# Decoder layer on one core: an early step's down products later, norm moments moved into and spread over feed-forward steps

## The chip, the cores and the metric

One core of a Trainium2 chip runs the whole program. The number compared is the time of an execution on the device in microseconds (us); the median of several executions is taken. PE is TensorE, DVE is VectorE, ACT is ScalarE, POOL is GpSimd, SP is SyncE, which here only issues transfers.

## What is computed

One decoder layer in float32 on `x` of 4 batches x 512 rows x 512 columns: causal self-attention with 16 heads, then attention over a context of 256 columns, then a gated feed-forward net of 2048 hidden columns, each added to its input and normalized over the 512 columns:

```python
x = _layernorm(x + _L0_attn_ref(x, Wq, bq, Wk, bk, Wv, bv, Wo, bo))
x = _layernorm(x + _L0_xattn_ref(x, ctx_1024, Wq, bq, Wk, bk))
x = _layernorm(x + _L0_ffn_ref(x, w_gate, w_up, w_down))
# _L0_ffn_ref: (silu(x @ w_gate.T) * (x @ w_up.T)) @ w_down.T
# _layernorm:  (x - mean) / sqrt(var + 1e-05), over the last axis
```

## The kernel before, in words

**Numbers.** A product in float32 is made of three products of rounded halves (`hi*hi`, `lo*hi`, `hi*lo`, helper `three`). Whoever casts the high half (mostly ACT) is followed by a subtraction on DVE or POOL that makes the low half; PE waits for both.

**Tiles.** The result is 16 tiles of 128 rows x 512 columns, numbered n = 4 x batch + s, held in `xb[batch][:, s, :]`.

**Stages.** First a loop over time slots does self-attention; after its last scores the "chain" (`CHAINS`) lists the remaining units of PE by hand: letters are kinds of work (m: the second attention's output of one tile, u: transposes that lay out the first pair's input, a, t, e, c: other parts of the second attention), each with the PSUM bank that it fills. A unit may start when the one before it in its bank has been emptied. DVE empties an m unit in `mixed`: it adds the tile (`tensor_tensor` into `xb`) and takes the moments of the sum for the second norm, a `bn_stats` and a `bn_aggr`. For tiles 0 to 7 (batches 0 and 1) POOL's `root` and ACT's `normalized` follow in the chain; tiles 8 to 15 (batches 2 and 3) have their `root` and `normalized` in the pair steps (`ROOTS`, `NORMS`: two tiles a step in steps 2 to 5, and 3 to 6).

**Pair steps.** The feed-forward net runs over pairs of batches: steps h = 0 to 15 (`HT` = 16) for batches 0 and 1, 16 to 31 for batches 2 and 3, one step for each block of 128 hidden columns. A step has seven products in the order p1, p6, p7, p2, p5, p4, p3 (a Strassen-like scheme: sums of the operands are multiplied, DVE combines the products into gate and up halves `u2`, `u3`, ...), each of six matmuls 128x512. From step 2 on, four down products (a row block of the result: `dn` times `g`) stand between them, P0 to P3 here, placed by the table `at`: P0 behind p6, P1 behind p2, P2 behind p4, P3 behind p3 (step 16, which turns to the second pair, has its own places p7, p2, p5, p4). Step 2 is the first with down products. DVE adds each into `xb` (`add_parts`).

**Who waits for whom.** P0 of an even step h begins a new pair of hidden blocks: PE waits for `glo_done`, POOL's low half of the gated block (`pair_rest`) of step h-1, and for `dnlo_done`, DVE's low half of the down weights (`pair_rows`) of step h-1. p2 of a step waits for `gated_done`, DVE's second gated half (`gated_b`) of the step before. SP loads the weights of step h+2 (`f_raw`) when `pair_rows` of step h is done.

**Last norms.** Tiles 0 to 7 are complete after step 17; their moments (`moments2`, DVE) stand in steps 18 and 19, four tiles in each, between `add_parts(h, 2)` and `pair_rows(h)`; POOL's `last_root` in the same steps; ACT's `finished` in steps 19 and 20, four in each, between the step's second `th` and its second `pair_half`. The two batches leave before the weights of steps 23 and 24 are asked for.

Of the kernel before, what the change touches and what calls it, by code (L numbers as in the profile page):

```python
# [27 lines left out]
ST = S // P  # L28
# [6 lines left out]
HT = HID // P  # L35
# [46 lines left out]

SECOND_PAIR = [(name, half) for name in ("B11", "T2", "T3", "B21", "T1", "T4", "B22") for half in range(2)]
TURN = HT - 1
ROOTS = {h: (2 * ST + 2 * (h - 2), 2 * ST + 2 * (h - 2) + 1) for h in range(2, 2 + ST)}
NORMS = {h + 1: tiles for h, tiles in ROOTS.items()}
BEHIND = {(TURN, "p6"): (0, 1), (TURN, "p7"): (2, 3), (TURN, "p2"): (4, 5), (TURN, "p5"): (6, 7), (TURN, "p4"): (8, 9),
          (TURN, "p3"): (10, 11), (TURN + 1, "p1"): (12, 13)}

# [76 lines left out]
def program(nc, ctx, d, out):  # L166
# [53 lines left out]
    xb = [sb(f"xb{b}", [P, ST, E]) for b in range(B - 1)]  # L220
# [113 lines left out]
    def made(h, name):  # L334

        return len(ORDER) * h + ORDER.index(name) + 1
# [53 lines left out]
    def _(sp):  # L390
# [104 lines left out]
        for t in range(BEGIN, END):  # L495
# [14 lines left out]
            b, at = t // (TILES * G), t % (TILES * G)  # L510
# [21 lines left out]
                sp.dma_start(x1_dram[(B - 1) * P:B * P, :], res[:]).then_inc(x1_stored, 16)  # L532
        for h in range(4, NH):
            weights(h)
            if h == HT + 6:
                finished_rows(0)
            if h == HT + 7:
                finished_rows(1)
        for n in range(2 * ST - 1):
            b, s = B - 2 + n // ST, n % ST  # L540
# [11 lines left out]
    def _(pe):  # L552
# [266 lines left out]
        for h in range(NH - 1):  # L819
            for name in ORDER:  # L820
                product(h, name)
                for n in BEHIND.get((h, name), ()):
                    renewed(n)
                at = {"p6": 0, "p2": 1, "p4": 2, "p3": 3}
                if h == HT:
                    at = {"p7": 0, "p2": 1, "p5": 2, "p4": 3}
                if name in at:
                    for n in parts_of(h)[at[name]]:
                        beside_part(n)
        h, c = NH - 1, NH // 2 - 1  # L830
# [26 lines left out]
    def _(act):  # L857
# [105 lines left out]
        def normalized(n):  # L963
            tile = xb[n // ST][:, n % ST, :]
            act.wait_ge(lnmr_done, n + 1)
            act.activation(tile, tile, ACT.Identity, bias=veps2[0][:, n % (2 * ST), :], scale=rstd2[0][:, n % (2 * ST), :]).then_inc(ln_done[0], 1)

        def finished(n):
            tile = xb[2 * (n // (2 * ST)) + n // ST % 2][:, n % ST, :]
            act.wait_ge(nmr2_done, n + 1)  # L970
            act.activation(tile, tile, ACT.Identity, bias=nmr2[:, n % (2 * ST):n % (2 * ST) + 1],
                           scale=rstd2[1][:, n % (2 * ST), :]).then_inc(tile_done, 1)
# [34 lines left out]
        def pair_step(h):  # L1007
            act.wait_ge(product_done, made(h, "p1"))
            if h:
                act.wait_ge(gate_a_done, h)  # L1010
            act.copy(p1[:], pair_bank(h, "p1")).then_inc(p1_moved, 1)
            if h == TURN + 1:
                for n in (12, 13):
                    renewed(n)
            if 0 < h < NH - 1:
                basic_operands(h + 1)
            if h == TURN:
                for n in (0, 1, 2, 3):
                    renewed(n)
            if 0 < h < NH - 1:  # L1020
                summed_operands(h + 1)
            if h == TURN:
                for n in (4, 5):
                    renewed(n)
            act.wait_ge(gate_a_done, h + 1)
            if h:
                act.wait_ge(gate_read, twice(h - 1, 1))
            act.activation(th[:], pair_bank(h, "p2"), ACT.Tanh, scale=0.5).then_inc(th_done, 1)
            if h == TURN:
                for n in (6, 7):  # L1030
                    renewed(n)
            if h >= 2:
                pair_rows(h)
            if h == TURN:
                for n in (8, 9):
                    renewed(n)
            if h in NORMS:
                for n in NORMS[h]:
                    normalized(n)
            pair_half(h, 0)  # L1040
            if h == TURN:
                for n in (10, 11):
                    renewed(n)
            act.wait_ge(gate_b_done, h + 1)
            act.wait_ge(gate_read, twice(h, 0))
            act.activation(th[:], pair_bank(h, "p3"), ACT.Tanh, scale=0.5).then_inc(th_done, 1)
            if h in (HT + 3, HT + 4):
                for s in range(ST):
                    finished(ST * (h - HT - 3) + s)
            pair_half(h, 1)  # L1050

        for u in range(2):
# [7 lines left out]
        for t in range(BEGIN, END):  # L1060
# [23 lines left out]
            b, at = t // (TILES * G), t % (TILES * G)  # L1084
# [33 lines left out]
    def _(dve):  # L1118
# [135 lines left out]
        def mixed(n):  # L1254
            tile = xb[n // ST][:, n % ST, :]
            full(dve, ("m", n))
            dve.wait_ge(x1_in[n // ST], 16)
            dve.tensor_tensor(tile, over[PLACE["m", n][0]], tile, ALU.add).then_inc(z2_done[0], 1)
            dve.wait_ge(z2_done[0], n + 1)
            at = n % (2 * ST)  # L1260
            if n >= 2 * ST:
                dve.wait_ge(ln_done[0], at + 1)
            dve.bn_stats(stats2[0][:, at, :], tile).then_inc(stats2_done[0], 1)
            dve.wait_ge(stats2_done[0], n + 1)
            dve.bn_aggr(mv2[0][:, at, :], stats2[0][:, at, :]).then_inc(mv2_done[0], 1)

        def moments2(n):

            at = n % (2 * ST)
            if n >= 2 * ST:  # L1270
                dve.wait_ge(z2_done[1], at + 1)
                dve.wait_ge(tile_done, 2 * ST)
            else:
                dve.wait_ge(part_added, 2 * ST * (HT // 2 - 1) + n + 1)
            dve.bn_stats(stats2[1][:, at, :], xb[2 * (n // (2 * ST)) + n // ST % 2][:, n % ST, :]).then_inc(stats2_done[1], 1)
            dve.wait_ge(stats2_done[1], n + 1)
            dve.bn_aggr(mv2[1][:, at, :], stats2[1][:, at, :]).then_inc(mv2_done[1], 1)
# [28 lines left out]
        def pair_step(h):  # L1306
# [51 lines left out]
            dve.scalar_tensor_tensor(gated[:], half[:], 0.5, pair_bank(h, "p4"), ALU.mult, ALU.mult).then_inc(gated_done, 1)  # L1358
            if h != TURN + 1:
                add_parts(h, 2)  # L1360
            if h in (HT + 2, HT + 3):
                for s in range(ST):
                    moments2(ST * (h - HT - 2) + s)
            if h >= 2:
                pair_rows(h)
            dve.wait_ge(product_done, made(h, "p3"))
# [82 lines left out]
        s, at = ST - 1, 2 * ST - 1  # L1449
# [7 lines left out]
    def _(pool):  # L1457
# [175 lines left out]
        for t in range(BEGIN, END):  # L1633
# [13 lines left out]
            b, at = t // (TILES * G), t % (TILES * G)  # L1647
# [25 lines left out]
        for h in range(NH):  # L1673
            if h == 0:
                weight_sums(2)
            elif h < NH - 1:
                if h > 1:
                    weight_sums(h + 1)
                operands(h + 1)
            if h == TURN:  # L1680
                next_sums(3)
            pair_rest(h, 0)
            if h in ROOTS:
                for n in ROOTS[h]:
                    root(n)
            if TURN - 3 <= h < TURN:
                next_sums(h - TURN + 3)
            if h in (HT + 2, HT + 3):
                for s in range(ST):
                    last_root(ST * (h - HT - 2) + s)  # L1690
        pair_rest(NH - 1, 1)
        for n in range(2 * ST):
            last_root(2 * ST + n)
# [52 lines left out]
```

## Time and profile before

| what | us |
|---|---|
| median of 3 runs | 973.81 (972.51 to 975.72) |
| the profiled execution's own time | 973.03 |
| its span, first to last instruction | 971.2 |
| outside the span (973.03 - 971.2) | 1.8 |
| PE busy | 929.9 |
| DVE busy | 728.6 |
| POOL busy | 598.1 |
| ACT busy | 514.4 |

The span reads as three parts: self-attention and the first part of the chain to about 440 us, the rest of the chain to 474 us, and the 32 pair steps from 474 us to the tail at about 950 us. In most pair steps from step 3 on PE has eleven products of 1.36 us in a row (seven and four), 14.96 us. A matmul's end is modelled and overlaps the next one's start, so what PE loses at a wait is read best from starts: two neighbouring groups of two matmuls start 0.45 us apart when nothing holds them.

### The profile page before, as it was taken

Reading aid. Unit: us, or ns where it says so; the run is one execution under the profiler, and the core shown is the slowest. Engines: PE = TensorE matmul, PEld = TensorE weight load, DVE = VectorE, ACT = ScalarE, POOL = GpSimd, SP = SyncE. Lnnn points to the kernel's source line nnn. Section 1 sums busy time; section 2 is a strip of 40 time slices with the busy share of each in tenths; the row PEclk is TensorE's granted clock in tenths of the full one; section 3 lists DMA queues with packets and bytes.
Section 4 is the critical chain, followed back from the end, with each engine's and each line's share of the span. In section 5 each row is a group of like instructions: output and inputs, shape, how many; then the busy total and the mean of one; then the engine's idle time right before and its main releaser. Section 6 shows DMA issues by size and latency. Waiting matters only on the chain.

```text
span 971.2 us, 16196 instructions
## 1 busy us (share of the span) xinstructions
PE 929.9 (96%) x5272; PEld 756.6 (78%) x5272; DVE 728.6 (75%) x1589; ACT 514.4 (53%) x1150; POOL 598.1 (62%) x645
## 2 busy tenths in 40 slices
PE   7888999999999978999999999999999999999997
PEld 5666888888887856887778888888878788888885
DVE  5667778778877876779776777777877877767777
ACT  4577777777877776566244433333534263333333
POOL 2467746745865546457468766667846776665644
PEclk9999999999999999999999999999999999999999
DMA  6976666965867770012101201111011023111112
GB/s 222 255 198 169 181 175 170 258 169 141 223 182 200 200 251 1 23 59 103 57 0 66 65 33 66 49 51 65 33 43 56 33 109 109 39 60 65 33 33 87
DMA packets 40883, 105.20 MB, mean 108 GB/s; under 512 B 4960, under 2 KB 5344, under 8 KB 38752
## 3 DMA queue, kind: packets, MB, share of 16 engines
q1 hardware_dynamic: 40800, 104.16, 36.5%
q8 instruction: 44, 0.72, 0.3%
q14 instruction: 39, 0.32, 0.1%
HBM read 78.98 MB, written 25.17 MB: 107 GB/s over the span
## 4 chain that ended last, share of the span: by engine, by line
PE 76%; DVE 8%; ACT 5%; POOL 5%; issue 3%; DMA 3%; SPq 0%; POOLq 0%; DVEq 0%; ACTq 0%
PE pd L711 26%; PE pj L659 15%; PE pj L711 10%; PE pg L711 5%; PE pu L711 5%; PE pv L702 4%; PE ps L674 4%; PE pa L687 2%; PE pb L687 2%; POOL raw L1461 1%; PE pc L687 1%; ACT e L945 1%; DMA qk_scratch<-raw 1%; POOL raw L1466 1%; POOL raw L1470 1%
## 5 line engine op out<-in xcount | busy, mean ns | idle before, releaser
L901 ACT ACTIVATE prob<-prob,nmax 128x512 f32<-128x512 f32 (+3 forms) x256 | 143.8, 562 | 72.9 <-DVE nmax L1165 71.9
L1165 DVE CUSTOM_DVE_ANT_0 prob<-ps,mask 128x512 f32<-128x512 f32 (+3 forms) x256 | 124.1, 487 | 71.9 <-PE ps L674 66.3
L674 PE MATMUL ps<-ks,qs 128*128 128x256 f32 (+2 forms) x256 | 104.9, 412 | 7.1 <-DVE nmax L1165 5.4
L1628 POOL TENSOR_TENSOR g_lo<-gated,g_hi 128x512 fp32r<-128x512 f32 x32 | 49.5, 1548 | 95.3 <-ACT g_hi L1005 95.3
L1298 DVE TENSOR_TENSOR xb<-pd,xb 128x512 f32<-128x512 f32 x116 | 79.4, 685 | 27.4 <-PE pd L711 27.4
L1461 POOL TENSOR_TENSOR raw<-raw,cos 128x512 f32<-128x512 f32 x32 | 42.3, 1322 | 90.6 <-DVE pj L1147 75.1
L1621 POOL TENSOR_TENSOR wop_lo<-wsum,wop_hi 128x512 fp32r<-128x512 f32 x64 | 81.7, 1300 | 1.3 <-ACT wop_hi L990 1.3
L1005 ACT CAST g_hi<-gated 128x512 fp32r<-128x512 f32 x32 | 19.9, 622 | 111.7 <-DVE gated L1358 111.7
L711 PE MATMUL pd<-dn_hi,g_hi 128*128 128x512 f32 x244 | 75.6, 391 | 2.4 <-POOL g_lo L1628 1.1
L711 PE MATMUL pd<-dn_hi,g_lo 128*128 128x512 f32 x244 | 75.1, 389 | 0.0
L711 PE MATMUL pd<-dn_lo,g_hi 128*128 128x512 f32 x244 | 75.1, 389 | 0.0
L990 ACT CAST wop_hi<-wsum 128x1024 fp32r<-128x1024 f32 x32 | 33.8, 1055 | 63.8 <-POOL wsum L1606 63.8
L1601 POOL TENSOR_TENSOR wsum<-f_raw 128x256 f32<-128x256 f32 x32 | 23.7, 742 | 66.5 <-DMA f_raw<-in_w_ffn 66.3
L674 PEld LDWEIGHTS ps<-ks,qs 128*128 128x128 f32 x256 | 48.8, 191 | 17.7 <-DVE nmax L1165 7.9
L659 PE MATMUL pj<-xT_hi,w_hi 128*128 128x512 f32 x128 | 51.9, 405 | 5.1 <-ACT xT_hi L871 5.1
L711 PEld LDWEIGHTS pd<-dn_hi,g_hi 128*128 128x128 f32 x244 | 45.5, 188 | 13.1 <-issue 2.1
L1470 POOL TENSOR_TENSOR raw<-raw,qk_hi 128x512 fp32r<-128x512 f32 x32 | 42.4, 1324 | 18.9 <-ACT qk_hi L895 18.9
L711 PEld LDWEIGHTS pd<-dn_hi,g_lo 128*128 128x128 f32 x244 | 45.8, 188 | 9.6
L711 PEld LDWEIGHTS pd<-dn_lo,g_hi 128*128 128x128 f32 x244 | 45.8, 188 | 9.5
L659 PE MATMUL pj<-xT_hi,w_lo 128*128 128x512 f32 x128 | 51.6, 403 | 1.4 <-DVE w_lo L1122 1.4
L659 PE MATMUL pj<-xT_lo,w_hi 128*128 128x512 f32 x128 | 51.5, 402 | 0.6 <-POOL xT_lo L1485 0.6
L687 PE MATMUL pb<-ident,prob 128*128 128x128 f32 x256 | 49.1, 274 | 0.1
(525 smaller groups left out, 2814.4 us busy)
## 6 DMA issues: line engine op xcount, KB each, us to landing
f_raw<-in_w_ffn SPq DMA_DIRECT2D x32, 768.0 KB, 4.2
qs<-qk_scratch SPq DMA_DIRECT2D x64, 256.0 KB, 4.9
ks<-qk_scratch SPq DMA_DIRECT2D x60, 256.0 KB, 7.4
qk_scratch<-qk_hi SPq DMA_DIRECT2D x32, 256.0 KB, 2.1
qk_scratch<-raw SPq DMA_DIRECT2D x32, 256.0 KB, 2.5
res<-in_x SPq DMA_DIRECT2D x4, 1024.0 KB, 5.3
x_scratch<-res SPq DMA_DIRECT2D x4, 1024.0 KB, 6.1
xb<-x_scratch SPq DMA_DIRECT2D x4, 1024.0 KB, 5.9
```

The lines of the kernel that those rows point to most:

```text
L659: mm = pe.matmul(over[at], *pairs[i], start=i == 0, stop=i == len(pairs) - 1)
L674: pe.matmul(ps[:, t % 2, 0:w], qs[n % 2][:, r, s * P:(s + 1) * P], ks[n % 2][:, r, 0:w], start=True, stop=True).then_inc(s_done, 1)
L687: mm = pe.transpose(dst[:, c:c + P], prob[:, t % PROBS, k * P:(k + 1) * P], ident[:])
L702: mm = pe.matmul(pv[D * r:D * r + D, s * P:(s + count) * P], vg[n // G % 2][:, k, c:c + D], pT[:, r, at * P:(at + count) * P], start=(k == ...
L711: mm = pe.matmul(dst, stationary(k)[a], moving(k)[c], start=(first and part == 0 and k == 0), stop=(final and part == 2 and k == n - 1))
L901: act.activation(prob[:, t % PROBS, 0:w], prob[:, t % PROBS, 0:w], ACT.Exp, bias=nmax[:, n % 2, i:i + 1], scale=-1.0, accum_out=rsum[:, n ...
L1165: dve.tensor_tensor_reduce(prob[:, t % PROBS, 0:w], ps[:, t % 2, 0:w], mask[:, S - w:S], -D ** -0.5, 3e38, ALU.add, ALU.min, accum_out=nma ...
L1298: dve.tensor_tensor(tile, pd[:, 2 + n % 2, :], tile, ALU.add).then_inc(part_added, 1)
L1461: pool.tensor_tensor(raw[:, u, :], raw[:, u, :], cos[:], ALU.mult).then_inc(cos_done, 1)
L1470: pool.tensor_tensor(raw[:, u, :].bitcast(F32R), raw[:, u, :], qk_hi[:, u, :].bitcast(F32), ALU.subtract).then_inc(qklo_done, 1)
L1621: pool.tensor_tensor(lo[:, 3 + k:5 + k, :], wsum[:, k:k + 2, :], hi[:, 3 + k:5 + k, :], ALU.subtract).then_inc(woplo_done, 1)
L1628: pool.tensor_tensor(lo, (gated, gated_b)[b][:], hi.bitcast(F32), ALU.subtract).then_inc((glo_done, glo_b_done)[b], 1)
```

## The change

Three edits. (1) In step 2 the down products use the places of step 16: P0 behind p7 and not p6, P2 behind p5 and not p4, P3 behind p4 and not p3. (2) The moments of tiles 8 to 15 leave `mixed` in the chain; a new `moments_mixed` takes one tile a step in steps 2 to 9 on DVE, behind `add_parts(h, 2)` and ahead of `pair_rows(h)`; `root` goes with it, `normalized` is a step later: one tile a step, steps 3 to 10. (3) The moments of the last norms of tiles 0 to 7 take two tiles a step in steps 18 to 21 and not four in 18 and 19; `last_root` goes with them; `finished` takes two tiles a step in steps 19 to 22 and stands ahead of the step's first `pair_half`; the two batches leave two steps later.

```diff
--- before.py
+++ after.py
@@ -82,8 +82,9 @@
 
 SECOND_PAIR = [(name, half) for name in ("B11", "T2", "T3", "B21", "T1", "T4", "B22") for half in range(2)]
 TURN = HT - 1
-ROOTS = {h: (2 * ST + 2 * (h - 2), 2 * ST + 2 * (h - 2) + 1) for h in range(2, 2 + ST)}
-NORMS = {h + 1: tiles for h, tiles in ROOTS.items()}
+MOMENTS = {h: 2 * ST + h - 2 for h in range(2, 2 + 2 * ST)}
+LAST_MOMENTS = {HT + 2 + n // 2: (n, n + 1) for n in range(0, 2 * ST, 2)}
+FINISHED = {h + 1: tiles for h, tiles in LAST_MOMENTS.items()}
 BEHIND = {(TURN, "p6"): (0, 1), (TURN, "p7"): (2, 3), (TURN, "p2"): (4, 5), (TURN, "p5"): (6, 7), (TURN, "p4"): (8, 9),
           (TURN, "p3"): (10, 11), (TURN + 1, "p1"): (12, 13)}
 
@@ -532,9 +533,9 @@
                 sp.dma_start(x1_dram[(B - 1) * P:B * P, :], res[:]).then_inc(x1_stored, 16)
         for h in range(4, NH):
             weights(h)
-            if h == HT + 6:
+            if h == HT + 8:
                 finished_rows(0)
-            if h == HT + 7:
+            if h == HT + 9:
                 finished_rows(1)
         for n in range(2 * ST - 1):
             b, s = B - 2 + n // ST, n % ST
@@ -822,7 +823,7 @@
                 for n in BEHIND.get((h, name), ()):
                     renewed(n)
                 at = {"p6": 0, "p2": 1, "p4": 2, "p3": 3}
-                if h == HT:
+                if h in (2, HT):
                     at = {"p7": 0, "p2": 1, "p5": 2, "p4": 3}
                 if name in at:
                     for n in parts_of(h)[at[name]]:
@@ -1034,9 +1035,10 @@
             if h == TURN:
                 for n in (8, 9):
                     renewed(n)
-            if h in NORMS:
-                for n in NORMS[h]:
-                    normalized(n)
+            if h - 1 in MOMENTS:
+                normalized(MOMENTS[h - 1])
+            for n in FINISHED.get(h, ()):
+                finished(n)
             pair_half(h, 0)
             if h == TURN:
                 for n in (10, 11):
@@ -1044,9 +1046,6 @@
             act.wait_ge(gate_b_done, h + 1)
             act.wait_ge(gate_read, twice(h, 0))
             act.activation(th[:], pair_bank(h, "p3"), ACT.Tanh, scale=0.5).then_inc(th_done, 1)
-            if h in (HT + 3, HT + 4):
-                for s in range(ST):
-                    finished(ST * (h - HT - 3) + s)
             pair_half(h, 1)
 
         for u in range(2):
@@ -1256,8 +1255,13 @@
             full(dve, ("m", n))
             dve.wait_ge(x1_in[n // ST], 16)
             dve.tensor_tensor(tile, over[PLACE["m", n][0]], tile, ALU.add).then_inc(z2_done[0], 1)
+            if n < 2 * ST:
+                moments_mixed(n)
+
+        def moments_mixed(n):
+
+            tile, at = xb[n // ST][:, n % ST, :], n % (2 * ST)
             dve.wait_ge(z2_done[0], n + 1)
-            at = n % (2 * ST)
             if n >= 2 * ST:
                 dve.wait_ge(ln_done[0], at + 1)
             dve.bn_stats(stats2[0][:, at, :], tile).then_inc(stats2_done[0], 1)
@@ -1358,9 +1362,10 @@
             dve.scalar_tensor_tensor(gated[:], half[:], 0.5, pair_bank(h, "p4"), ALU.mult, ALU.mult).then_inc(gated_done, 1)
             if h != TURN + 1:
                 add_parts(h, 2)
-            if h in (HT + 2, HT + 3):
-                for s in range(ST):
-                    moments2(ST * (h - HT - 2) + s)
+            if h in MOMENTS:
+                moments_mixed(MOMENTS[h])
+            for n in LAST_MOMENTS.get(h, ()):
+                moments2(n)
             if h >= 2:
                 pair_rows(h)
             dve.wait_ge(product_done, made(h, "p3"))
@@ -1680,14 +1685,12 @@
             if h == TURN:
                 next_sums(3)
             pair_rest(h, 0)
-            if h in ROOTS:
-                for n in ROOTS[h]:
-                    root(n)
+            if h in MOMENTS:
+                root(MOMENTS[h])
             if TURN - 3 <= h < TURN:
                 next_sums(h - TURN + 3)
-            if h in (HT + 2, HT + 3):
-                for s in range(ST):
-                    last_root(ST * (h - HT - 2) + s)
+            for n in LAST_MOMENTS.get(h, ()):
+                last_root(n)
         pair_rest(NH - 1, 1)
         for n in range(2 * ST):
             last_root(2 * ST + n)
```

What the order of instructions becomes, at three places. First PE in step 2, from the end of p6 to the start of p2 (`t12T` is p6's, `t34T` p7's, `x2T` p2's, `dn` a down product's operand). Before:

```order
L711 MATMUL pj<-t12T_lo,wop_hi 128x512 x2
L711 MATMUL pd<-dn_hi,g_hi 128x512 x2
L711 MATMUL pd<-dn_hi,g_lo 128x512 x2
L711 MATMUL pd<-dn_lo,g_hi 128x512 x2
L711 MATMUL pd<-t34T_hi,wop_hi 128x512 x2
L711 MATMUL pd<-t34T_hi,wop_lo 128x512 x2
L711 MATMUL pd<-t34T_lo,wop_hi 128x512 x2
L711 MATMUL pd<-x2T_hi,wop_hi 128x512 x2
```

Now:

```order
L712 MATMUL pj<-t12T_lo,wop_hi 128x512 x2
L712 MATMUL pd<-t34T_hi,wop_hi 128x512 x2
L712 MATMUL pd<-t34T_hi,wop_lo 128x512 x2
L712 MATMUL pd<-t34T_lo,wop_hi 128x512 x2
L712 MATMUL pd<-dn_hi,g_hi 128x512 x2
L712 MATMUL pd<-dn_hi,g_lo 128x512 x2
L712 MATMUL pd<-dn_lo,g_hi 128x512 x2
L712 MATMUL pd<-x2T_hi,wop_hi 128x512 x2
```

P0 has changed places with p7.

Second DVE in the chain, around the tile of unit m10 (`xb2<-pj`), up to the low half that empties bank pv (`t12T_lo<-pv`). Before:

```order
L1283 TENSOR_TENSOR dn_lo0<-f_raw0,dn_hi0 128x512
L1258 TENSOR_TENSOR xb2<-pj,xb2 128x512
L1263 BN_STATS stats2<-xb2 128x6
L1265 BN_AGGR mv2<-stats2 128x2
L1283 TENSOR_TENSOR dn_lo0<-f_raw1,dn_hi0 128x512
L1245 TENSOR_TENSOR x3T_lo<-pj,x3T_hi 128x2x256
L1245 TENSOR_TENSOR t12T_lo<-pv,t12T_hi 128x4x128
```

Now:

```order
L1287 TENSOR_TENSOR dn_lo0<-f_raw0,dn_hi0 128x512
L1257 TENSOR_TENSOR xb2<-pj,xb2 128x512
L1287 TENSOR_TENSOR dn_lo0<-f_raw1,dn_hi0 128x512
L1244 TENSOR_TENSOR x3T_lo<-pj,x3T_hi 128x2x256
L1244 TENSOR_TENSOR t12T_lo<-pv,t12T_hi 128x4x128
```

The two moments are gone; the same is so behind each of the other seven `mixed` of batches 2 and 3.

Third DVE in step 2, behind the first gated half. Before:

```order
L1358 SCALAR_TENSOR_TENSOR gated<-half,pu 128x512
L1298 TENSOR_TENSOR xb<-pd,xb 128x512
L1283 TENSOR_TENSOR dn_lo<-f_raw,dn_hi 128x512
L1368 TENSOR_TENSOR pj<-pj,u 128x512
L1298 TENSOR_TENSOR xb<-pd,xb 128x512
```

Now:

```order
L1362 SCALAR_TENSOR_TENSOR gated<-half,pu 128x512
L1302 TENSOR_TENSOR xb<-pd,xb 128x512
L1267 BN_STATS stats<-xb 128x6
L1269 BN_AGGR mv<-stats 128x2
L1287 TENSOR_TENSOR dn_lo<-f_raw,dn_hi 128x512
L1373 TENSOR_TENSOR pj<-pj,u 128x512
L1302 TENSOR_TENSOR xb<-pd,xb 128x512
```

One tile's moments stand ahead of `dn_lo`; steps 3 to 9 read the same. In step 19 there were four such pairs at this place, and now there are two.

## Rows read from the trace of the kernel before

**Rows 1.** The page, busy microseconds, share of the span and instructions of each engine.
```profile
PE 929.9 (96%) x5272; PEld 756.6 (78%) x5272; DVE 728.6 (75%) x1589; ACT 514.4 (53%) x1150; POOL 598.1 (62%) x645
```

**Rows 2.** PE's waits in the whole span: total us, times, longest us.
```profile
PE pv L657 <- DVE t12T_lo L1245: 2.0, 2, 1.2
PE pd L711 <- POOL g_lo L1628: 1.1, 1, 1.1
PE pd L711 <- issue: 1.0, 1, 1.0
```

**Rows 3.** Timeline of PE in step 2: start us, us, engine, line, operation, [idle before].
```profile
495.77 0.61 PE L711 MATMUL pj<-t12T_lo,wop_hi 128*128 128x512 f32 x2
497.48 0.73 PE L711 MATMUL pd<-dn_hi,g_hi 128*128 128x512 f32 x2 [1.09 <-POOL g_lo L1628]
498.97 0.62 PE L711 MATMUL pd<-t34T_hi,wop_hi 128*128 128x512 f32 x2
```

**Rows 4.** Timeline of POOL, the same stretch.
```profile
491.50 2.56 POOL L1621 TENSOR_TENSOR wop_lo<-wsum,wop_hi 128x512 fp32r<-128x512 f32 x2
496.16 1.27 POOL L1628 TENSOR_TENSOR g_lo<-gated,g_hi 128x512 fp32r<-128x512 f32 x1 [2.10 <-ACT g_hi L1005]
```

**Rows 5.** Timeline of PE at the start of step 20.
```profile
775.25 0.61 PE L711 MATMUL pj<-t12T_lo,wop_hi 128*128 128x512 f32 x2
776.82 0.70 PE L711 MATMUL pd<-dn_hi,g_hi 128*128 128x512 f32 x2 [0.95 <-issue]
778.28 0.62 PE L711 MATMUL pd<-t34T_hi,wop_hi 128*128 128x512 f32 x2
```

**Rows 6.** Timeline of DVE in step 19.
```profile
772.86 0.68 DVE L1275 BATCH_NORM_STATS2 stats<-xb 128x6 f32<-128x512 f32 x1
...
776.06 0.66 DVE L1283 TENSOR_TENSOR dn_lo<-f_raw,dn_hi 128x512 fp32r<-128x512 f32 x1
```

**Rows 7.** Timeline of PE at the end of the chain of units.
```profile
447.77 0.66 PE L657 MATMUL pj<-ident,e 128*128 128x128 f32 x4 [0.75 <-DVE xb L1258]
449.66 0.66 PE L657 MATMUL pv<-ident,e 128*128 128x128 f32 x4 [1.23 <-DVE t12T_lo L1245]
...
461.68 0.60 PE L657 MATMUL pc<-ident,t_odd 128*128 128x128 f32 x4
463.08 0.66 PE L657 MATMUL pv<-ident,t_odd 128*128 128x128 f32 x4 [0.80 <-DVE t12T_lo L1245]
```

**Rows 8.** Timeline of DVE, the same stretch.
```profile
448.48 0.18 DVE L1265 BATCH_NORM_AGGREGATE mv<-stats 128x2 f32<-128x6 f32 x1
448.91 0.69 DVE L1245 TENSOR_TENSOR t12T_lo<-pv,t12T_hi 128x512 fp32r<-128x512 f32 x1 [0.25 <-ACT t34T_hi L956]
...
459.80 0.69 DVE L1263 BATCH_NORM_STATS2 stats<-xb 128x6 f32<-128x512 f32 x1
460.53 0.18 DVE L1265 BATCH_NORM_AGGREGATE mv<-stats 128x2 f32<-128x6 f32 x1
...
462.35 0.68 DVE L1245 TENSOR_TENSOR t12T_lo<-pv,t12T_hi 128x512 fp32r<-128x512 f32 x1
```

**Rows 9.** Timeline of ACT, the same stretch.
```profile
447.73 0.58 ACT L956 CAST t12T_hi<-pv 128x512 fp32r<-128x512 f32 x1
```

**Rows 10.** Timelines of DVE, POOL and PE, end of step 3, start of step 4.
```profile
523.30 0.68 DVE L1283 TENSOR_TENSOR dn_lo<-f_raw,dn_hi 128x512 fp32r<-128x512 f32 x1
526.33 0.69 DVE L1380 SCALAR_TENSOR_TENSOR gated_b<-half,pu 128x512 f32<-128x512 f32 x1
523.52 1.62 POOL L1628 TENSOR_TENSOR g_lo<-gated,g_hi 128x512 fp32r<-128x512 f32 x1 [2.25 <-ACT g_hi L1005]
527.53 0.62 PE L711 MATMUL pd<-dn_hi,g_hi 128*128 128x512 f32 x2
530.25 0.62 PE L711 MATMUL pu<-x2T_hi,wop_hi 128*128 128x512 f32 x2
```

**Rows 11.** Timelines of DVE (end of step 18) and PE (step 19).
```profile
762.37 0.69 DVE L1380 SCALAR_TENSOR_TENSOR gated_b<-half,pd 128x512 f32<-128x512 f32 x1
763.47 0.62 PE L711 MATMUL pd<-x2T_hi,wop_hi 128*128 128x512 f32 x2
```

## The prediction, made before the changed kernel ran

> **What bounds the kernel now.** I read the page first: PE is busy for 929.9 of 971.2 us [rows 1], so a gain must come out of the some 40 us in which PE stands, and only where PE itself is what everybody else follows. Then the list of PE's waits [rows 2]; the reader is to see in it three entries that touch lines of the diff: the low half `t12T_lo` from DVE (2.0 us in two waits, the chain), the low half `g_lo` from POOL (1.1 us, one wait) and a wait of 1.0 us without a name. Then the timelines around each: the first down product of step 2 [rows 3], the first down product of step 20 [rows 5], and two transposes into bank pv near the end of the chain [rows 7]. Last, an ordinary step, for what spare time the waits there have [rows 10]. From 463.5 us to the tail PE stands only at step 2, at step 20 and around the turn between the pairs (steps 15 and 16), which the change leaves as it is. So every microsecond that PE gains at one of these places should reach the end.
>
> **Part 1, step 2.** P0 wants `g_lo` of step 1, which POOL writes from 496.16 to 497.43 [rows 4]; PE stands until 497.48. From the last pair of p6 at 495.77 to the first pair of p7 at 498.97 are 3.20 us [rows 3]; without a wait these are four pairs of 0.45 us, as two whole products, twelve matmuls or six pairs, take 530.25 - 527.53 = 2.72 us, 0.453 us a pair [rows 10]. So the loss is 3.20 - 1.81 = 1.39 us. With p7 first, PE has work of 1.36 us from 496.23 on: p7's operands (`wop_lo`, POOL) were ready at 491.50 + 2.56 = 494.06 [rows 4]. P0 then starts at 496.23 + 1.36 = 497.59, some 0.16 us after `g_lo`. That is thin, but POOL, ACT and DVE reach `g_lo` of step 1 through work that all starts from PE's own products of steps 0 and 1, so the margin moves with PE. P2 and P3 go ahead of p4 and p3; they wait for DVE's additions of P0 and P1, which come two products earlier than they are asked for. I take 1.39 us; the ends are 0 (the margin fails by more than 1.5 us) and 1.39.
>
> **Part 2, the last norms.** In step 19 DVE does four pairs of moments between 772.86 and 776.06, 0.80 us a tile, and only then `dn_lo`, which ends at 776.06 + 0.66 = 776.72 [rows 6]. PE's first down product of step 20 starts at 776.82 [rows 5]: the nameless wait is for `dn_lo`. From 775.25 to 778.28 are 3.03 us against 1.81: a loss of 1.22 us. With two tiles in place of four, `dn_lo` of step 19 ends 1.60 us sooner, by 775.1, before P0's turn at 775.70, and step 18 hands on 1.60 us less delay besides. The two tiles that go into steps 20 and 21 each must fit there: in an ordinary odd step `dn_lo` is done at 523.98 and wanted at 527.53, 3.55 us to spare; `gated_b` is done at 527.02 and p2 wants it at 530.25, 3.23 to spare; `g_lo` ends at 525.14, 2.39 to spare [rows 10]. Two tiles take 1.60 of the first two. Step 18 with its four tiles shows the same from the other side: `gated_b` ended at 763.06, just 0.41 us before p2 at 763.47 [rows 11], and PE did not stand. `finished` on ACT moves ahead of a cast that waits for DVE anyway, and off the path from `gated_b` to the next step. The outputs leave two steps later, 100 us before the end. I take 1.22 us; the ends are 0 and 1.22.
>
> **Part 3, the chain.** DVE has no gap from 448.91 to 463 us, and PE waits for it twice: for the `t12T_lo` at 462.35, which empties pv for the transposes at 463.08 (idle 0.80), and for the one at 448.91 (idle 1.23) [rows 7, 8]. The pair of moments takes 0.83 us here (459.80 to 460.63, the end of the pair by its pitch) and two such pairs, of m9 and m10, lie between 448.91 and 462.35. Without them DVE is 1.65 us ahead, more than PE's 0.80. Idle time is counted from modelled ends; by the starts of the transposes (0.43 us for four) it is nearer 1.0. I take 0.9, ends 0 and 1.0. At the first wait the moments of m8 end at 448.66; ACT's half was ready at 447.73 + 0.58 = 448.31 [rows 9]. Without moments DVE could start as early as 448.35 or so, and not at 448.91. Why it started only 0.25 us after the pair, no row shows; so 0 to 0.55 us, and I take 0.3, about the middle. The moments of m11 to m15 stand beside matmuls that PE does without a wait: nothing.
>
> **What part 3 puts into the pair steps.** Eight pairs, one in each of steps 2 to 9, 0.80 us of DVE; 0.80 of 3.55 and of 3.23 us spare [rows 10], hidden. In step 2 PE comes 1.39 us sooner and DVE only partly; there the spare time of `gated_b` is 3.23 - 1.39 - 0.80 = 1.0 us, still above nothing, and step 3 restores it, as DVE waits for PE in every step. POOL's root and ACT's `normalized` become one tile a step and not two: less in steps 2 to 6, more to step 10, in engines that are 62% and 53% busy [rows 1]. Nothing needs these tiles before step 12.
>
> A rule can be held against this. In step 3 POOL's `g_lo` takes 1.62 us and overlaps `dn_lo` [rows 10], where it took 1.27 in step 1 [rows 4]. The Trainium skill, "SBUF — State Buffer", section on who interferes with whom, says that a DVE instruction with two SBUF inputs and a GpSimd one that reads SBUF exclude each other, and whichever starts first holds the port to its end. The longer row agrees with that. By this rule `dn_lo`, pushed back by 0.80 us, would start inside `g_lo` and wait for it, up to one `g_lo` or 1.3 us, and `g_lo` itself would be the shorter one. By rows alone, a step with one pair then uses 0.80 + 1.3 = 2.1 of 3.55 us, and one with two pairs 1.60 + 1.3 = 2.9 of 3.23 us: hidden still, but in steps 18 to 21 only just. It stays out of the sum and is the mechanism of the slower rival.
>
> **Sum.** 1.39 + 1.22 + 0.9 + 0.3 = 3.8 us. The profiled execution took 973.03 (span 971.2), 0.8 below the median of 973.81. From the median 3.8 less is 970.0 us, 0.39% faster; from the profiled execution it would be 969.2.
>
> **Rivals.** (a) One of the three gains does not come. Either p7 ahead of P0 only moves the wait, since `g_lo` then comes later too (lost 1.39: 971.4), or the chain's wait passes from DVE to ACT or to the transposes' own inputs (lost 1.2: 971.2), or `dn_lo` of step 19 is still late (lost 1.22: 971.2). For it: the margin of 0.16 us, and DVE at its limit for 14 us of the chain. Against it: each wait has one named cause, and the cause is cut by more than the wait. (b) Two fail, or small new waits appear in the pair steps: 972 to 973.3. (c) The change does not pay and costs: in steps 2 to 9 `dn_lo` or `gated_b` comes too late. The place is P0 of an even step and p2 of any; the point is where the pair and what it collides with take more than 3.23 us in a step. Then a pair lies on the path in full, 8 x 0.80 = 6.4 us, less 3.8: 976.4 us. Against it: four pairs, 3.2 us, left PE without a wait in step 18. (d) More than forecast: the first wait of the chain goes for its whole 0.55 and DVE's lead removes more around the turn: 968.7 to 969.5.
>
> **How the numbers follow.** Forecast 0.60; (a) 0.24; (b) 0.06; (c) 0.05; (d) 0.05. The range 968.7 to 972.4 holds the forecast, (a), (d) and the near part of (b), and the 0.8 us by which runs of one kernel differ. About 0.3% of the time, 2.9 us, is what a measurement of this kernel tells from no change: 970.9 is the border. Faster by more: (d), nearly all of the forecast and a fifth of (a), 0.65. Within: 0.29. Slower: (c) and a little for what I don't see, 0.06.
>
> **What would show it.** In the changed profile PE should have no idle before P0 of step 2 and P0 of step 20, and none before the transposes into pv near 461 us; the transposes near 449 us should wait under 1.2 us; the steps 3 to 14 and 18 to 30 should all take 14.96 us. p1 of step 0 should start near 473.3 and not 474.47, p1 of step 3 near 507.2 and not 509.85. If any even step from 4 to 10 shows idle time of PE before its first down product, or any p2 does, the spare times were read wrongly.

## The result, and the profile after

The changed kernel takes **969.17 us** (median of 7 executions, 968.34 to 970.74) where the kernel before, beside it, takes 973.40 (972.01 to 975.72): a ratio of 0.9953, 95% interval 0.9941 to 0.9964. Forecast were 970.0 us and a range of 968.7 to 972.4. The profiled execution took 968.91 us, its span is 967.1 in place of 971.2.

The page's busy line after the change, to be held against [rows 1]:

```profile
PE 929.7 (96%) x5272; PEld 756.2 (78%) x5272; DVE 733.9 (76%) x1589; ACT 514.9 (53%) x1150; POOL 598.2 (62%) x645
```

PE does the same work in a span that is 4.1 us shorter. DVE, which has the same 1589 instructions, is busy 5.3 us longer; that is no new work, as the section on the prediction shows. Of the list of PE's waits, the two entries of the kernel before that named `g_lo` and "issue" ahead of bank pd [rows 2] are gone, and `t12T_lo` has gone from 2.0 us in two waits to one wait:

```profile
PE pj L658 <- DVE xb L1257: 0.7, 1, 0.7
PE pv L658 <- DVE t12T_lo L1244: 0.7, 1, 0.7
```

**Step 2**, against [rows 3, 4]. First PE's timeline (start, us, engine, line, operation), then POOL's:

```profile
495.65 0.61 PE L712 MATMUL pd<-t34T_lo,wop_hi 128*128 128x512 f32 x2
496.10 0.66 PE L712 MATMUL pd<-dn_hi,g_hi 128*128 128x512 f32 x2
...
497.51 0.62 PE L712 MATMUL pd<-x2T_hi,wop_hi 128*128 128x512 f32 x2
```

```profile
494.68 1.29 POOL L1633 TENSOR_TENSOR g_lo<-gated,g_hi 128x512 fp32r<-128x512 f32 x1 [2.11 <-ACT g_hi L1006]
```

p7 stands ahead of P0 now. `g_lo` ends at 495.97, and P0 begins 0.13 us later without a wait. Steps 0 to 2 take 507.03 - 472.98 = 34.05 us (the starts of p1 of steps 0 and 3), where they took 35.38: 1.33 us.

**Step 20**, against [rows 5, 6]; PE, then DVE in step 19:

```profile
772.39 0.61 PE L712 MATMUL pj<-t12T_lo,wop_hi 128*128 128x512 f32 x2
772.85 0.62 PE L712 MATMUL pd<-dn_hi,g_hi 128*128 128x512 f32 x2
```

```profile
769.44 0.66 DVE L1279 BATCH_NORM_STATS2 stats<-xb 128x6 f32<-128x512 f32 x1
770.13 0.18 DVE L1281 BATCH_NORM_AGGREGATE mv<-stats 128x2 f32<-128x6 f32 x1
770.23 0.66 DVE L1287 TENSOR_TENSOR dn_lo<-f_raw,dn_hi 128x512 fp32r<-128x512 f32 x1
```

Behind the second pair of moments `dn_lo` is done at 770.89, 1.96 us before P0. The step takes 785.09 - 770.13 = 14.96 us, as its neighbours do, in place of 16.19: 1.23 us.

**The chain**, PE, against [rows 7]:

```profile
447.66 0.66 PE L658 MATMUL pj<-ident,e 128*128 128x128 f32 x4 [0.74 <-DVE xb L1257]
449.06 0.66 PE L658 MATMUL pv<-ident,e 128*128 128x128 f32 x4 [0.74 <-DVE t12T_lo L1244]
...
461.15 0.63 PE L658 MATMUL pc<-ident,t_odd 128*128 128x128 f32 x4
461.61 0.60 PE L658 MATMUL pv<-ident,t_odd 128*128 128x128 f32 x4
```

The wait near 461 us is gone, the one near 449 us is 0.74 us in place of 1.23. A stretch that repeats well from one execution to the next is the one from the second of the four transposes `pa<-ident,xb` near 390 us to step 0: 84.40 us before, 83.00 after, so the chain gives 1.40. With 1.33 and 1.23 that makes 3.96 of the 4.00 us by which the work from 390 us to the last matmul is shorter; the rest, 0.04, is in steps 15 and 16, the turn between the pairs.

### The profile page after: what moved, and what is told of

It reads as the page before. It is cut to its first block, busy times and chain, and to the rows that moved or that the text cites. A ratio compares the mean times of both kernels' runs of the same rounds, so it can differ in the third digit from the quotient of the medians.

```text
span 967.1 us, 16196 instructions
## 1 busy us (share of the span) xinstructions
PE 929.7 (96%) x5272; PEld 756.2 (78%) x5272; DVE 733.9 (76%) x1589; ACT 514.9 (53%) x1150; POOL 598.2 (62%) x645
## 4 chain that ended last, share of the span: by engine, by line
PE 77%; DVE 6%; POOL 6%; ACT 5%; DMA 3%; issue 3%; SPq 0%; POOLq 0%; DVEq 0%; ACTq 0%
PE pd L712 27%; PE pj L660 14%; PE pj L712 10%; PE pg L712 5%; PE pu L712 5%; PE pv L703 3%; PE ps L675 3%; PE pa L688 2%; PE pb L688 2%; POOL raw L1466 1%; POOL raw L1475 1%; PE pc L688 1%; ACT e L946 1%; POOL raw L1471 1%; DMA qk_scratch<-raw 1%
## 5 line engine op out<-in xcount | busy, mean ns | idle before, releaser
L1633 POOL TENSOR_TENSOR g_lo<-gated,g_hi 128x512 fp32r<-128x512 f32 x32 | 46.3, 1448 | 79.7 <-ACT g_hi L1006 79.7
```

Source lines behind the costliest of these rows:

```text
L1633: pool.tensor_tensor(lo, (gated, gated_b)[b][:], hi.bitcast(F32), ALU.subtract).then_inc((glo_done, glo_b_done)[b], 1)
```

## Experiments

The stretch from 390 us to step 0 is called the chain below: 84.40 us before, 83.00 in the changed kernel. Some expectations count it from 379.5 or 380 us, so their absolute figures (91.0, 93.54) are longer than these. Where nothing else is said, the lengths of steps are differences of the starts of p1. The edits are shown shortened. e4 to e7 ran once each (972.76, 969.10, 968.85 and 972.65 us, where the kernel before beside them took 975.25); only their traces are used.

**Each edit alone, on the kernel before.**

```
 e1:  -if h == HT:             +if h in (2, HT):        # places of the down products
```

> Only the first edit, on the kernel before: in step 2 the down products stand at p7, p2, p5, p4. Theory (three waits that have nothing to do with each other): step 2 alone gains what it gained in the full change, 1.33 us from the start of step 0 to the start of step 3 (35.38 us before, 34.05 after); the chain and step 20 stay (step 0 starts at 474.47, step 20 takes 16.19 us). Median 1.33 below the kernel before, ratio 0.9986. Rival (the edits help each other: the margin of 0.13 us that g_lo had at P0 in the changed kernel comes from DVE's lead after the chain): without the moved moments g_lo comes some tenths later against PE, a part of the wait stays, and steps 0 to 2 take 34.3 us or more.

```
 e2:  mixed(n): moments only for n < 8;  pair_step: if h in MOMENTS: moments_mixed(MOMENTS[h])
      root and normalized one tile a step; the rest as before
```

> Only the second edit, on the kernel before: the moments of tiles 8 to 15 go from the chain into steps 2 to 9, one a step. Theory: step 0 starts 1.49 us sooner, at 472.98, as in the full change; in step 2 P0 still waits for g_lo of step 1, so steps 0 to 2 still take 35.4 us, and step 20 takes 16.2. Ratio 0.9985. Rival (the one moment in step 2 and the two waits are not independent): P0 of step 2 waits longer or shorter by some tenths, since dn_lo and POOL's root now stand in other places; steps 0 to 2 then take 34.6 or 36.2 us, 0.8 either way, one pair of moments.

```
 e3:  LAST_MOMENTS: two tiles a step in steps 18 to 21, FINISHED one step later, outputs at HT + 8, HT + 9
```

> Only the third edit, on the kernel before: moments of tiles 0 to 7 by two a step in steps 18 to 21, finished rows in steps 19 to 22, outputs two steps later. Theory: step 20 takes 14.96 us in place of 16.19, all else stays: 1.23 us less, ratio 0.9987; dn_lo of steps 18 to 21 is ready 1.96 us ahead of P0 and gated_b 2.0 ahead of p2, as in the changed kernel. Rival (finished rows ahead of pair_half, or outputs that leave two steps later, cost a wait elsewhere that the full change hides): 0.3 us or less of gain.

Each gave what it gave in the full change. e1: ratio 0.9989 (0.9978 to 1.0001), steps 0 to 2 take 34.07 us, the chain 84.35. e2: 0.9977 (0.9966 to 0.9989), chain 83.00, steps 0 to 2 35.44. e3: 0.9991 (0.9979 to 1.0002), step 20 14.96, chain 84.41, steps 0 to 2 35.40. The three ratios multiplied are 0.9957, beside 0.9953. With so little in each, the interval of e1 or e3 alone reaches no change; the steps in the trace decide, and they agree with the first theory to 0.05 us. Where an expectation names an absolute start of step 0, it missed by up to 2.1 us (475.25, 475.05 and 474.96), since executions differ by that much before 390 us; more on this at the end. PE at P0 of step 2, first e1, where the moved moments are not there to help, then e2, where P0 still stands behind p6:

```profile
497.92 0.62 PE L711 MATMUL pd<-t34T_lo,wop_hi 128*128 128x512 f32 x2
498.37 0.65 PE L711 MATMUL pd<-dn_hi,g_hi 128*128 128x512 f32 x2
```

```profile
496.36 0.61 PE L712 MATMUL pj<-t12T_lo,wop_hi 128*128 128x512 f32 x2
498.08 0.74 PE L712 MATMUL pd<-dn_hi,g_hi 128*128 128x512 f32 x2 [1.10 <-POOL g_lo L1633]
```

In e1 `g_lo` (POOL, 496.95 + 1.29 = 498.24) is again 0.13 us ahead of P0: the margin has nothing to do with the chain, as it moves with PE.

**What in the chain makes the waits.** Moments put back at tile 8's place, or at those of tiles 9 and 10, or at all but tile 8's:

```
 e4:  -if n < 2 * ST:   +if n < 2 * ST + 1:    moments_mixed(n)          # and none in step 2
 e5:  +if n in (9, 10): moments_mixed(n - 1)                             # and none in steps 2, 3
 e9:  +if n > 8:        moments_mixed(n - 1)                             # and only tile 15's in step 9
```

> The changed kernel, with the moments of tile 8 back in the chain and none in step 2. Theory (DVE's queue set the first wait): the transposes near 449 us are 0.60 us later again and the later one near 461 us is not, so the chain from 379.5 us to the start of step 0 is 0.60 longer than in the changed kernel (93.54 there). Rival (the prediction's middle, ACT's half or the transposes set a part of it): 0.3 us or less comes back.

> The changed kernel, with two pairs of moments back in the chain where those of tiles 9 and 10 stood (they are of tiles 8 and 9 now), and none in steps 2 and 3. In the changed kernel DVE has t12T_lo for the transposes near 461 us done at 460.08 and PE starts on them at 461.61: 1.53 us to spare. Theory one (only the moments count): two pairs are 1.66 us, so PE waits 0.1 to 0.2 us. Theory two (the moments also push dn_lo onto POOL's work: in the kernel before the two dn_lo here took 0.95 and 1.20 us, in the changed one 0.77 and 0.68, 0.70 us between them): DVE is 2.35 us later, and the whole 0.87 us comes back. The wait near 449 us stays gone in both. Chain from 379.5 to step 0: 93.7 or 94.4 us.

> The changed kernel, with seven of the eight pairs of moments back in the chain, each one tile later (at tile 9's place stand those of tile 8, and so on), so that only the pair behind tile 8's addition is gone from it; the last tile's stands in step 9. Theory (from the run with two pairs back, which lost nothing): the pair at tile 8 alone sets both waits, because without it DVE is 0.6 us ahead of POOL and the two dn_lo miss POOL's work; the chain is as short as in the changed kernel (no wait over 0.2 us for the transposes near 461 us, the one near 449 us 0.74), and the time is that of the changed kernel, ratio 0.9953 to the kernel before. Theory of the prediction (each pair counts on its own): the 0.87 us near 461 us comes back, ratio 0.9962; the later pairs cost nothing in either.

e4: the wait near 449 us is 1.23 us again, the transposes there come 0.49 later than in the changed kernel (0.60 was expected), and the chain is 83.37, 0.37 longer. The later wait stays gone. e5: chain 83.07; the two pairs cost next to nothing, a little under theory one's 0.1 to 0.2 us, and the 0.87 us of theory two did not come back. e9: seven of eight pairs stand in the chain, it takes 83.06 us, and the ratio is 0.9959 (0.9944 to 0.9974). So to take away one pair, the one behind tile 8's addition, takes both waits away. For the wait near 461 us that pair is not alone the cause, as it stood in e4 and that wait stayed gone: tile 8's pair and the later ones make it together. How they do is read from four timelines. The kernel before, DVE and then POOL:

```profile
458.21 0.95 DVE L1283 TENSOR_TENSOR dn_lo<-f_raw,dn_hi 128x512 fp32r<-128x512 f32 x1
...
460.63 1.20 DVE L1283 TENSOR_TENSOR dn_lo<-f_raw,dn_hi 128x512 fp32r<-128x512 f32 x1
```

```profile
457.88 0.74 POOL L1570 TENSOR_TENSOR t_odd<-xb 128x256 f32<-128x256 f32 x1
...
460.55 0.74 POOL L1601 TENSOR_TENSOR wsum<-f_raw 128x256 f32<-128x256 f32 x1
```

And e9, DVE and then POOL:

```profile
458.54 0.68 DVE L1289 TENSOR_TENSOR dn_lo<-f_raw,dn_hi 128x512 fp32r<-128x512 f32 x1
...
460.56 0.66 DVE L1289 TENSOR_TENSOR dn_lo<-f_raw,dn_hi 128x512 fp32r<-128x512 f32 x1
```

```profile
458.61 1.21 POOL L1577 TENSOR_TENSOR t_odd<-xb 128x256 f32<-128x256 f32 x1
...
460.60 1.22 POOL L1581 TENSOR_TENSOR t_odd<-t_odd,xb 128x256 f32<-128x256 f32 x1
```

(`t_odd` are sums of blocks of the pair steps' input, `wsum` sums of blocks of the weights.) In the kernel before, both `dn_lo` begin inside an instruction of POOL (0.33 and 0.08 us after its start) and end 0.54 us after POOL's end. In e9 both begin 0.07 and 0.04 us ahead of POOL's, take the usual 0.68 and 0.66 us, and it is POOL's that last 1.2. With the pair at tile 8, DVE comes 0.33 + 0.07 = 0.40 us later against POOL's `t_odd` and loses 0.95 + 1.20 - 0.68 - 0.66 = 0.81 us more here; without it DVE is early enough for the two other pairs. From e5 the reserve is read: with these two pairs `t12T_lo` was done at 461.26, PE took it at 461.32, so 0.06 us are left and 0.81 more make a wait. No run delays DVE by anything other than moments; that tile 8's pair acts by the delay alone is read from the timelines.

**dn_lo ahead of the moments.**

```
 e6:  +pair_rows(h)  (moments of step h)  -pair_rows(h)
```

> The changed kernel, with dn_lo ahead of the moments in each step and not behind them. Theory (dn_lo and POOL's g_lo get in each other's way, and the one that starts first goes through): in steps 3 to 9 dn_lo takes 0.68 us again and not 1.24, g_lo 1.62 and not 1.30; dn_lo is ready 3.55 us before P0 and not 2.17, g_lo 2.40 and not 2.72, gated_b 3.23 - 0.80 = 2.43 before p2 and not 2.21. Rival (the longer dn_lo comes from the moments themselves, which it follows on DVE): it is 0.68, but g_lo stays at 1.30. The time: no change, within 0.3 us of the changed kernel from step 0 on.

DVE and POOL in step 6 of the changed kernel, where the moments come first:

```profile
565.36 0.68 DVE L1267 BATCH_NORM_STATS2 stats<-xb 128x6 f32<-128x512 f32 x1
566.07 0.18 DVE L1269 BATCH_NORM_AGGREGATE mv<-stats 128x2 f32<-128x6 f32 x1
566.17 1.24 DVE L1287 TENSOR_TENSOR dn_lo<-f_raw,dn_hi 128x512 fp32r<-128x512 f32 x1
```

```profile
565.57 1.30 POOL L1633 TENSOR_TENSOR g_lo<-gated,g_hi 128x512 fp32r<-128x512 f32 x1 [1.03 <-ACT g_hi L1006]
```

and in e6:

```profile
565.29 0.68 DVE L1287 TENSOR_TENSOR dn_lo<-f_raw,dn_hi 128x512 fp32r<-128x512 f32 x1
```

```profile
565.50 1.62 POOL L1633 TENSOR_TENSOR g_lo<-gated,g_hi 128x512 fp32r<-128x512 f32 x1 [1.89 <-ACT g_hi L1006]
```

The first theory holds: whichever of the two begins first goes through, and the other lasts longer. `dn_lo` is ready 3.55 us before P0 and `g_lo` 2.40, as expected; `gated_b` 2.77 before p2, where 2.43 was expected, as DVE has an idle gap of 0.42 us in that step of the kernel before, and it took up a part of the pair. The chain (82.97) and the steps are those of the changed kernel: all of this is hidden.

**How many pairs a step holds.** The extra moments are written to slots that nothing reads before they are used anew.

```
 e7:  +for _ in range((h - 2) // 2): spare(MOMENTS[h])      # bn_stats and bn_aggr once more each
```

> The changed kernel, with pairs of moments repeated: 1 extra pair in steps 4 and 5, 2 in steps 6 and 7, 3 in steps 8 and 9, each ahead of the step's own (the extra results are used by nothing). One pair leaves dn_lo 2.17 us before P0 and gated_b 2.21 before p2. Theory (spare time goes by 0.80 us a pair and PE waits when it is gone): 1.4 left in steps 4 and 5, 0.6 in 6 and 7, and in 8 and 9 four pairs need 0.2 us more than there is, or nothing, as step 18 of the kernel before held four pairs with 0.37 to spare and its step 19, the second in a row, fell short by 1.2. So steps 5 to 8 take 14.96 us, and steps 9 and 10 together lose 0 to 1.4 us. Rival (c) of the prediction: a pair that is repeated lies on the path from the second on, so steps 5 to 10 lose 0.8 us for each extra pair, some 9 us.

Steps 5 to 8 take 14.96 us, with one extra pair (`dn_lo` 1.6 to 1.8 us ahead of P0) and with two (0.96, then 0.38). With four pairs in each of steps 8 and 9, steps 9 and 10 take 16.09 and 16.39 us, 1.13 and 1.43 too many: 2.56 us where at most 1.4 were expected, far from the rival's 9. DVE and PE, the end of step 8 and of step 9:

```profile
603.66 0.69 DVE L1398 SCALAR_TENSOR_TENSOR gated_b<-half,pg 128x512 f32<-128x512 f32 x1
```

```profile
604.40 0.73 PE L713 MATMUL pg<-x2T_hi,wop_hi 128*128 128x512 f32 x2 [0.83 <-DVE gated_b L1398]
...
618.05 0.70 PE L713 MATMUL pd<-dn_hi,g_hi 128*128 128x512 f32 x2 [1.11 <-issue]
```

After the first full step it is `gated_b` that is late, after the second `dn_lo` (the wait has no name in the row, as in step 20 of the kernel before). Between the two, a step that ends with little to spare hands its delay to the next: 0.96 us to spare became 0.38 with the same three pairs.

**What is left in the chain.** In the changed kernel ACT does two casts of weights ahead of `t12T_hi`, for which DVE and then PE stand:

```profile
446.81 0.60 ACT L985 CAST wop_hi<-f_raw 128x512 fp32r<-128x512 f32 x1
447.32 0.40 ACT L986 CAST wop_hi<-f_raw 128x256 fp32r<-128x256 f32 x1
447.63 0.58 ACT L957 CAST t12T_hi<-pv 128x512 fp32r<-128x512 f32 x1
```

```
 e8:   -SPLIT_W1 = ENDS["m", 8] - 3    +SPLIT_W1 = ENDS["u", 5] + 1
 e10:  as e8, and the moments of tile 7 behind pair_input(5) on DVE, its root inside operands(0) on POOL,
       its normalized row one slot ahead of SPLIT_DN[0] on ACT
```

> The changed kernel, with ACT's first two casts of step 0's weights (wop_hi, 446.81 to 447.7) put behind the casts t12T_hi and t34T_hi of the chain. In the changed kernel DVE stands 0.71 us for ACT's t12T_hi before its t12T_lo at 448.31, and PE waits 0.74 us behind that. Theory (ACT's order has become the bound there): DVE goes on at 447.6, PE's transposes near 449 us wait 0.1 us, and step 0 starts 0.6 us sooner against the chain's start. Rival (POOL, which gets its wop_hi later, becomes late with its sums t_even, done 0.3 us before PE wants them): half of it or nothing.

> As the run before, and the moments of tile 7, which stand ahead of the maxima of the last two energies on DVE (442.94 to 443.76), come after the half t34T_lo near 449 us, with POOL's root and ACT's normalized row moved behind them. Theory: the maxima, the exponentials, the scales and tile 8's addition come 0.8 us sooner, so PE's wait of 0.74 us at 447.66 for that addition goes too; step 0 starts 0.6 + 0.7 = 1.3 us sooner than in the changed kernel, ratio 0.994 to the kernel before. Rival (the place is full: DVE has no idle time from 448.3 to 460.7, and the pair of 0.83 us put there brings back the wait near 461 us, for which 0.0 to 1.5 us are to spare): 0.5 us sooner or less.

e8 gains 0.80 us at the transposes near 449 us and has given all but 0.06 of it back by step 0, most of it 9 us later; its chain takes 82.94, ratio 0.9968 (0.9957 to 0.9979), no better than the changed kernel. The rival had it. PE in e8:

```profile
449.77 0.66 PE L658 MATMUL pv<-ident,e 128*128 128x128 f32 x4
...
458.76 0.63 PE L658 MATMUL pv<-ident,t_even 128*128 128x128 f32 x4 [0.43 <-POOL t_even L1579]
```

POOL had its sums of `t_even` ready 0.34 us ahead of PE in the changed kernel (457.13 against 457.47); with PE sooner and POOL not, they are late. In e10 everything from the maxima on is sooner, POOL's input too: ACT's cast of the sums of weights, for which POOL stands, begins at 448.71 in place of 450.49, in an execution that is 0.24 us ahead at 390 us. The chain takes 81.46 us, 1.54 less than the changed kernel's, and the wait near 461 us doesn't come back. The ratio, 0.995 (0.9934 to 0.9966), couldn't tell it from the changed kernel, so both ran once more in the same rounds.

> The changed kernel once more, timed on the same chip and in the same rounds as the run that follows. Expected: its own steps as before, 91.0 us from the first product of the chain after 380 us to step 0, 34.05 for steps 0 to 2, 14.96 for step 20; ratio to the kernel before 0.9953 within 0.0012.

> The kernel with ACT's casts and tile 7's moments moved, beside the changed kernel. Expected from its trace: the chain to step 0 is 1.5 us shorter than the changed kernel's, everything after it the same, so the ratio to the kernel before is 0.9953 - 0.0015 = 0.9938. Rival (the 1.5 us is something of the one profiled execution): ratio as the changed kernel's, and a chain of 91.0 us.

f1: 969.52 us, ratio 0.9943 (0.9923 to 0.9963), chain 82.99, steps 0 to 2 34.07, step 20 14.96. f2: **967.64 us**, ratio 0.9924 (0.9906 to 0.9941), chain 81.36. Counted from the product `ps<-c_lo,p_hi` near 383 us, to which the expected 91.0 fits, f1 takes 91.00 us to step 0 and f2 89.35. So this version is faster than both kernels by its trace, 1.5 and 1.6 us below the changed one in two executions; the medians of f1 and f2 differ by 1.88 us, though their intervals overlap. PE in f2:

```profile
448.12 0.66 PE L658 MATMUL pj<-ident,e 128*128 128x128 f32 x4 [0.20 <-DVE xb L1257]
448.72 0.66 PE L658 MATMUL pv<-ident,e 128*128 128x128 f32 x4
...
461.46 0.60 PE L658 MATMUL pv<-ident,t_odd 128*128 128x128 f32 x4
```

## Why the prediction was right, and where it wasn't

**Part 1, step 2: right, but for one margin behind it.** Forecast 1.39 us, measured 1.33 (e1: 1.31). The margin of `g_lo` was taken as 0.16 us and is 0.13, and it moves with PE, as argued. `gated_b` was to have 1.0 us to spare in step 2; it had 1.28. That step 3 restores the spare time was too quick: it had 1.77, and step 4 the full 2.21.

**Part 2, the last norms: right.** Forecast 1.22, measured 1.23 in the full change and alone.

**Part 3, the chain: the place right, both sizes near, half of the cause of the larger one missed.** Forecast 0.3 + 0.9, measured 1.40. e4 parts it: tile 8's pair alone costs 0.37 at the end of the chain (0.49 by the transposes' starts), inside the 0 to 0.55 that were given, and the seven later pairs cost 84.40 - 83.37 = 1.03 while tile 8's stands, a little above the 0 to 1.0. The step that failed is "two such pairs, of m9 and m10, lie between 448.91 and 462.35. Without them DVE is 1.65 us ahead, more than PE's 0.80", as far as it makes these pairs the whole cause. To take them away is enough, as e4 shows, but they do not make the wait: both stood in e5 and in e9, and it was gone all the same. They use up DVE's reserve, to 0.06 us. The term that the prediction did not have is the 0.81 us that both `dn_lo` lose in POOL's instructions, once tile 8's pair has put DVE 0.4 us back against POOL. By the starts of the two `t12T_lo` DVE is ahead by (462.35 - 448.91) - (459.40 - 448.31) = 2.35 us in the changed kernel, and not by 1.65. The 0.9 came out because the change takes away both halves of the cause, and to take one is enough: in e4 one `dn_lo` fell into POOL's work again (1.17 us), but the later pairs were gone, and PE did not wait. That 0.9 was so near is in part luck. The text of the prediction had this mechanism in hand, but looked for it only in the pair steps. The two longer `dn_lo` were in the same timeline of DVE as [rows 8].

**What the pair steps get: hidden, as forecast; the price by collision was too high.** A bound of one whole `g_lo`, 1.3 us, was taken for `dn_lo` that starts inside it. In steps 2 to 9 it became 1.24 - 0.68 = 0.56 us longer. With two pairs, in steps 18 to 21, it starts behind `g_lo`'s end and takes 0.66 us, so those steps have 1.96 us left and not "only just" enough. The rule of the Trainium skill, "SBUF — State Buffer", section on who interferes with whom, by which the instruction that comes first holds the port to its end, agrees with e6 and e9 in both directions: where DVE's `dn_lo` (0.68 us undisturbed) is the second of the two, it ends 0.54 us behind POOL's end; where POOL is the second, its 128x256 sums (0.74 us) end 0.60 us behind DVE's end in e9, and `g_lo` (1.30 us) 1.15 us behind it in e6.

**The rivals.** (a) and (b) did not occur: each edit alone gave its gain. (c) did not either, and its point lies well off: in e7 two steps in a row hold three pairs, where they have one, the second with 0.38 us left, and with four in two steps in a row it is `gated_b` and `dn_lo` that are late, as (c) had it. One step alone held four in the kernel before [rows 11]. (d) is a part of the truth: the chain gave 0.2 us more than the sum had, which with the rest makes 3.96 for 3.8. But its mechanism did not come: the turn gave 0.04 us, and the first wait went for 0.49 of its 0.55.

**The time.** 970.0 was made with the median shown then, 973.81. Beside a median of 973.40 the same 3.8 us would have been 969.6; measured are 969.17. That this lies in the interval of (d) comes by half from the lower median.

**DVE's 5.3 us.** The tile view (instructions, then min/median/max in ns), first of the kernel before and then of the changed one:

```profile
L1283 DVE TENSOR_TENSOR dn_lo<-f_raw,dn_hi x32: 657/681/1201, 458.2 to 948.9; 128x512 fp32r<-128x512 f32 x32
L1628 POOL TENSOR_TENSOR g_lo<-gated,g_hi x32: 1267/1619/1629, 485.4 to 949.7; 128x512 fp32r<-128x512 f32 x32
```

```profile
L1287 DVE TENSOR_TENSOR dn_lo<-f_raw,dn_hi x32: 657/682/1242, 456.9 to 944.8; 128x512 fp32r<-128x512 f32 x32
L1633 POOL TENSOR_TENSOR g_lo<-gated,g_hi x32: 1284/1297/1628, 483.9 to 945.6; 128x512 fp32r<-128x512 f32 x32
```

Summed, DVE's `dn_lo` takes 26.3 us in place of 22.5: time blocked by the other engine counts as busy time. The rest is in `g_lo<-gated_b`, another subtraction of DVE, at 31.7 in place of 28.1 (lengths overlap those of the neighbours, so the two sums exceed 5.3). It was 29.3 in f1, the same kernel, so only a part of it belongs to the change. POOL is no less busy for it: its `g_lo` takes 46.3 us in place of 49.5, but the first instruction of `root` and `last_root` together 11.8 in place of 7.2.

## What to carry to other kernels

When an instruction takes longer in one place than its like elsewhere, look at what the other engine runs at that moment before the instructions around it are blamed: here 0.4 us of lead on DVE decided who was first, and with that a wait of 0.9 us of PE. Work that is moved off a full stretch should be tested one piece at a time, and the gains of the pieces need not add up: one of eight pairs taken away gave 1.34 of the 1.40 us (e9), the other seven alone gave 1.03 (e4). And a gain that only makes one engine earlier (e8) is lost at the next wait on another, unless what feeds that one moves too (e10).

## What the runs showed of the hardware

A `dn_lo` that started 0.04 us ahead of POOL's instruction (e9) took 0.66 us, one that started 0.08 us behind (the kernel before) 1.20; that so little decides had not been expected.

The executions' spread comes from before 390 us. The transposes `pa<-ident,xb` there start between 389.68 and 393.38 us in the 14 profiled executions, which run the same code up to then, while the chain behind them repeats to 0.1 us: 84.35 to 84.41 in the three kernels with the old chain, 82.97 to 83.00 in the five with the new one. The granted clock differs too. Windows of 3 us (us, busy time of PE, PEld, DVE, ACT and POOL, granted clock, DMA) in the changed kernel, and in f2:

```profile
376.00:379.00 3.00, 2.92 (x9) 2.16 (x9) 1.37 (x4) 2.42 (x7) 2.17 (x2) 0.50 0.01 3
379.00:382.00 3.00, 3.00 (x17) 2.47 (x17) 0.46 (x1) 0.00 (x0) 0.90 (x1) 0.97 0.00 0
```

```profile
376.00:379.00 3.00, 1.30 (x8) 0.66 (x6) 2.08 (x7) 2.48 (x9) 3.00 (x3) 1.00 0.00 0
379.00:382.00 3.00, 2.48 (x11) 2.09 (x12) 1.09 (x4) 2.00 (x5) 2.15 (x2) 1.00 0.03 8
```

The clock is 0.50, the lower level of 1.2 GHz, in the one execution, and not in the other, which had 0.85 between 362 and 370 us. PE had stood 0.76 and 0.92 us shortly before in the first, and f2 has the same two waits at full clock, so these waits alone do not bring the fall. Nor does this fall explain the spread: the transposes start at 389.98 us in the execution with it and at 391.46 in the other. How much of the 3.7 us is the clock's and what else differs was not settled. With such a spread 12 executions gave intervals of 0.1%, so steps were compared in the traces.
